# Attention with q and k projected transposed, products of four heads in a row, and the division by the sums moved behind the products

## What was changed

q and k are projected with features on the partitions: the weights are the stationary operand, 256 tokens stream by, twice as many matmuls of half the columns. Their transposes and the splits out of the transposed tile go. Rope then multiplies by cosine and sine tables on VectorE, a DMA swaps neighbouring partitions of the sine product, and GpSimd adds, rounds and subtracts. The stacks are filled in halves, k's now one buffer instead of two. Layer norm's scaling and the split of the attention output go to GpSimd. The softmax weights are transposed undivided; every fourth copy of them out of PSUM goes to VectorE. The value products of four heads are issued together, first all of the first key tile, then all of the second, each head into its own 32 partitions. The inverses of the sums are spread over 32 columns by VectorE, transposed by TensorE, copied by ScalarE, and multiplied onto the outputs by VectorE. The start is written as a prologue for row 0 in place of two empty rows. In the FFN only names change.

```diff
-            def product(b, h):
...
-                nc.tensor.matmul(bank[rows, 0:S], v_sb[:, b.c, 0, h * DH:(h + 1) * DH], probt[:, h % 2, 0:S], start=True, stop=False)
-                nc.tensor.matmul(bank[rows, P:S], v_sb[:, b.c, 1, h * DH:(h + 1) * DH], probt[:, h % 2, S:3 * P],
-                                 start=False, stop=True).then_inc(pv_done, 1)
+            def products(b, g):
...
+                pe.wait_ge(out_scaled, b.count(KT, g - 1))
+                pe.wait_ge(probt_copied_dve, copied_by_dve(b, HG * g))
+                pe.wait_ge(probt_copied_act, copied_by_act(b, HG * g + HG - 1))
                 bank = out_ps[g % 2]
+                for t, (queries, lo) in enumerate(((slice(0, S), 0), (slice(P, S), S))):
+                    for q in range(HG):
+                        h = HG * g + q
+                        nc.tensor.matmul(bank[q * DH:(q + 1) * DH, queries], v_sb[:, b.c, t, h * DH:(h + 1) * DH],
+                                         probt[:, h % 8, lo:lo + queries.stop - queries.start], start=(t == 0), stop=(t == 1))
+                pe.wait_ge(rcp_spread, b.count(HG, g + 1))
+                for t in range(TT):
+                    last = nc.tensor.transpose(bank[:, S + t * P:S + (t + 1) * P], rcp_wide[:, g % 2, t, :], identity[:, :])
+                last.then_inc(pv_done, 1)
...
             def body(b):
                 for s in range(H):
                     score(*b.head(s + 1))
-                    product(*b.head(s - 5))
-                    transpose_probs(*b.head(s - 3))
-                    if s in (3, 5):
-                        transpose("k", b + 1, (s - 3) // 2)
-                    if s in (7, 9):
-                        transpose("q", b + 1, (s - 7) // 2)
+                    transpose_probs(*b.head(s - 2))
+                    if s % HG == HG - 1:
+                        products(*b.group(s // HG - 1))
                     if s in (12, 14):
-                        transpose("x", b + 2, (s - 12) // 2)
+                        transpose_x(b + 2, (s - 12) // 2)
...
+            def project_across(name, b, u, tile):
...
+                for i, (wt, mv, k) in enumerate(steps):
+                    last = nc.tensor.matmul(proj_ps[u][:, tile * S:(tile + 1) * S], wt[:, k, cols], mv[:, k, :],
+                                            start=(i == 0), stop=(i == len(steps) - 1))
```

```diff
+            def rope(name, b, u):
...
+                    pool.wait_ge(rope_swapped[name][u], b.count(32, 32))
+                    nc.gpsimd.tensor_tensor(rope_sum[:, u, :, :], rope_sum[:, u, :, :], rope_swap[:, u, :, :],
                                             ALU.add).then_inc(rope_added[name], 1)
...
+                    nc.gpsimd.tensor_copy(t_hi[name][:, tiles, :], rope_sum[:, u, :, :]).then_inc(rope_added[name], 1)
...
+                    nc.gpsimd.tensor_tensor(t_lo[name][:, tiles, :], rope_sum[:, u, :, :], t_hi[name][:, tiles, :].bitcast(F32),
+                                            ALU.subtract).then_inc(rope_split[name], 1)
...
+            def rope_cos(name, b, u):
...
+                    if name == "q":
+                        dve.wait_ge(rope_split["k"], b.count(2, u + 1))
                     else:
+                        dve.wait_ge(rope_split["q"], b.count(2, u - 1))
+                    dve.wait_ge(projected[name], b.count(2, u + 1))
+                    rope_product(rope_sum, u, cos_sb)
...
+            def swap_pairs(name, b, u):
...
+                    for e in range(2):
+                        sp.dma_start(rope_swap[e::2, u, :, :], rope_sin[1 - e::2, u, :, :]).then_inc(rope_swapped[name][u], 16)
...
+            def scale_out(b, g):     
...
+                nc.vector.tensor_tensor(out_sb[:, g % 2, :], out_ps[g % 2][:, 0:S], rcp_across[:, :],
+                                        ALU.mult).then_inc(out_scaled, 1)
...
-                for t, (lo, hi) in enumerate(((0, P), (P, 3 * P))):
-                    last = nc.vector.tensor_scalar(prob[:, n, lo:hi], prob[:, n, lo:hi], row_rcp[:, n, t:t + 1], None, ALU.mult)
-                last.then_inc(normed, 1)
```

More of the change, by code:

```diff
@@ L33, with __init__, group @@
 class Batch:
-    def __init__(self, j, c):
-        self.j, self.c = j, c
+    def __init__(self, row):
+        self.row, self.c = row, row % 2
     def __add__(self, d):
[L40 to L44, removed]
+        return Batch(self.row + d)
     @property
     def exists(self):
-        return not isinstance(self.j, int) or 0 <= self.row < B
+        return 0 <= self.row < B
     @property
     def is_first(self):
-        return isinstance(self.j, int) and self.row == 0
+        return self.row == 0
     def head(self, h):
-        return self + h // H, h % H
+        return Batch(self.row + h // H), h % H
+    def group(self, g):
+        return Batch(self.row + g // HG), g % HG
     def count(self, per_row, n):
-        value = self.row * per_row + n
-        return max(value, 0) if isinstance(value, int) else value
+        return max(self.row * per_row + n, 0)
     def half_count(self, n):
-        return self.j * n + n
+        return self.row // 2 * n + n
 def each_batch(body):
     for row in range(B):
[L72 to L83, removed]
+        body(Batch(row))
 def attention_phase(nc, x, ctx_t, mask, g_xattn, wq_t, wk_t, wv_t, wo_t, bo, cos, sin, causal, ident, x2_dram):
@@ L198, in attention_phase, with dve_copies, copied_by_dve, copied_by_act @@
         block = ctx.enter_context(nc.Block())
+        def dve_copies(h):
+            return h % HG == 0
+        def copied_by_dve(b, h):
+            return max((b.row * H + h) // HG + 1, 0)
+        def copied_by_act(b, h):
+            n = b.row * H + h
+            return max(n - n // HG, 0)
         @block.sync
@@ L236, in load_mask @@
                 if b.exists:
-                    keys = mask[bass.ds(b.row, 1), :].to_broadcast([P, S])
+                    keys = mask[b.row:b.row + 1, :].to_broadcast([P, S])
                     sp.wait_ge(pad_ready, b.count(1, 0))
                     sp.dma_start(mask_int[:, :], keys).then_inc(mask_loaded, 16)
-            def stack_k(b):
+            def swap_pairs(name, b, u):
                 if b.exists:
[L247 to L253, removed]
@@ L255, in stack_q @@
-            def stack_q(b, u):
-                if b.exists:
[L258 to L266, removed]
+                    sp.wait_ge(rope_read[name], b.count(2, u + 1))
+                    for e in range(2):
+                        sp.dma_start(rope_swap[e::2, u, :, :], rope_sin[1 - e::2, u, :, :]).then_inc(rope_swapped[name][u], 16)
@@ L267, in stack_q, with stack_half @@
+            def stack_half(name, b, u):
+                if b.exists:
+                    sp.wait_ge(rope_split[name], b.count(2, u + 1))
+                    sp.wait_ge(scored, (b + -1).count(H, 8 * u + 8))
+                    parts = {"q": (t_hi["q"], t_hi["q"], t_lo["q"]), "k": (t_hi["k"], t_lo["k"], t_hi["k"])}[name]
+                    dst = stack[name][:, :, :].rearrange("r (t q) s -> r t q s", q=HG)
+                    for block_no, src in enumerate(parts):
                         for q in range(HG):
@@ L280, in body @@
                 load_residual(b + -1)
-                stack_q(b, 1)
-                stack_k(b + 1)
-                stack_q(b + 1, 0)
+                swap_pairs("q", b + 1, 0)
+                swap_pairs("q", b + 1, 1)
+                stack_half("k", b + 1, 0)
+                stack_half("q", b + 1, 0)
                 load_mask(b + 2)
                 store_x2(b + -1)
+                swap_pairs("k", b + 2, 0)
             load_weight(0)
[L288 to L291, removed]
+            load_weight(1)
+            load_x(Batch(0))
+            load_ctx(Batch(0))
+            load_mask(Batch(0))
+            load_weight(2)
+            swap_pairs("k", Batch(0), 0)
+            load_weight(3)
+            body(Batch(-1))
             each_batch(body)
-            body(Batch(B // 2, 0))
+            body(Batch(B))
             sp.wait_ge(x2_stored, 16 * B)
@@ L330, in residual, with split_out @@
                                             ALU.add).then_inc(res_ready, 1)
-            def body(b):
-                rope_add("k", b + 1, 1)
+            def split_out(b, g):
+                if b.exists:
+                    pool.wait_ge(out_rounded, b.count(KT, g + 1))
+                    nc.gpsimd.tensor_tensor(ot_lo[:, g, :], out_sb[:, g % 2, :], ot_hi[:, g, :].bitcast(F32),
+                                            ALU.subtract).then_inc(out_split, 1)
+            def body(b):
+                rope("k", b + 1, 0)
+                split_out(b + -1, 2)
+                rope("k", b + 1, 1)
+                residual(b + -1)
+                rope("q", b + 1, 0)
+                split_out(b + -1, 3)
+                rope("q", b + 1, 1)
+                inverse_std(b + 2)
                 for t in range(TT):
-                    rope_add("q", b + 1, t)
-                residual(b + -1)
```

(207 more changed lines are left out.)

259 lines of the change are left out of this document (112 added, 147 removed).

## The computation

```python
x = x + tanh(g_xattn) * attention(layernorm(x), ctx, ctx, mask)   # rope on q and k, causal, 16 heads of 32
x = x + tanh(g_ffn) * ffn(layernorm(x))                           # silu(x Wg) * (x Wu), then Wd
# attention:
q = apply_rope((Q @ Wq.T).reshape(b, s, 16, 32))    # k the same; v without rope
scores = einsum('bnhd,bmhd->bhnm', q, k) / sqrt(32) # masked, -inf
attn = softmax(scores, axis=-1)
out = einsum('bhnm,bmhd->bnhd', attn, v).reshape(b, s, 512)
return out @ Wo.T + bo
```

## The kernel as it stood

| | before |
|---|---|
| time, median of 3 runs | 2749.78 us (2749.7 to 2750.36) |
| profiled execution, its own time and its span | 2748.78 us, 2747.0 us |
| TensorE, whole span | 2681.7 us, 98% |
| VectorE, ScalarE, GpSimd, whole span | 69%, 45%, 13% |
| mean granted TensorE clock | 0.993 |
| in attention, 400 to 800 us: TensorE, VectorE, ScalarE, GpSimd | 400.0, 329.6, 235.8, 90.7 us |
| DMA share of that stretch | 0.45 |

### Profiler output for the unedited kernel

How to read it: one execution, slowest core, us unless ns; L and a number is a source line. 1 busy time by engine, 2 the same in 40 slices (tenths; PEclk the granted TensorE clock), 3 DMA queues, 4 the chain that set the end, 5 groups by cost and what they waited for, 6 DMA issues and landing times. The chain is left out here.

```text
span 2747.0 us, 49653 instructions
## 1 busy us (share of the span) xinstructions
PE 2681.7 (98%) x16506; PEld 2212.9 (81%) x16506; DVE 1893.3 (69%) x6209; ACT 1248.7 (45%) x3883; POOL 370.8 (13%) x294
## 2 busy tenths in 40 slices
PE   5999999999999999999999889999999999999999
PEld 4777777777777777777777578999999999999998
DVE  5888888888888888888888674555555555555554
ACT  3655556565555656565555562222222222222222
POOL 2212222222212222221222000000000000000000
PEclk9999999999999999999999989999999999999999
DMA  6453534444453444445453340000000000000000
GB/s 166 97 133 97 132 89 118 118 109 128 102 132 92 122 106 112 125 104 133 97 131 73 86 154 32 32 32 32 32 31 32 32 32 32 31 26 30 31 25 31
DMA packets 187007, 223.09 MB, mean 81 GB/s; under 512 B 22912, under 2 KB 142080, under 8 KB 186752
## 3 DMA queue, kind: packets, MB, share of 16 engines
q1 hardware_dynamic: 186752, 219.90, 30.3%
HBM read 85.59 MB, written 33.55 MB: 43 GB/s over the span
## 5 line engine op out<-in xcount | busy, mean ns | idle before, releaser
L568 DVE TENSOR_SCALAR prob<-prob,row_rcp 128x128 f32<-128x128 f32 (+1 forms) x1024 | 451.1, 481 | 149.2 <-PE probt_ps L729 139.3
L373 ACT ACTIVATE probt<-probt_ps 128x384 f32<-128x384 f32 x512 | 251.7, 492 | 606.6 <-PE probt_ps L729 604.9
L1096 PE MATMUL gu_ps<-ffn_xt_hi,ffn_hi 128*128 128x256 f32 x3072 | 500.0, 285 | 8.4 <-issue 5.1
L1006 DVE SCALAR_TENSOR_TENSOR silu<-th,gu_ps 128x256 f32<-128x256 f32 x384 | 161.8, 421 | 492.5 <-ACT th L912 492.5
L912 ACT ACTIVATE th<-gu_ps 128x256 f32<-128x256 f32 x384 | 147.6, 384 | 765.7 <-PE gu_ps L1096 765.7
L1096 PE MATMUL gu_ps<-ffn_xt_lo,ffn_hi 128*128 128x256 f32 x3072 | 492.9, 283 | 0.0
L1096 PEld LDWEIGHTS gu_ps<-ffn_xt_hi,ffn_hi 128*128 128x128 f32 x3072 | 444.2, 190 | 39.1 <-issue 9.4
L363 ACT ACTIVATE prob<-prob,neg_max 128x128 f32<-128x128 f32 (+1 forms) x1024 | 452.4, 446 | 13.2 <-DVE neg_max L551 13.0
L1096 PEld LDWEIGHTS gu_ps<-ffn_xt_lo,ffn_hi 128*128 128x128 f32 x3072 | 423.4, 191 | 0.0
L551 DVE CUSTOM_DVE_ANT_0 prob<-score_ps,mask_sb 128x128 f32<-128x128 f32 (+1 forms) x1024 | 320.1, 348 | 3.4 <-PE score_ps L718 3.4
L744 PE MATMUL out_ps<-probt,v_sb 128*32 128x256 f32 x1024 | 317.4, 391 | 0.0
(11 more groups left out here) (106 smaller groups left out, 4662.4 us busy)
## 6 DMA issues: line engine op xcount, KB each, us to landing
k_stack<-kt_hi SPq DMA_DIRECT2D x256, 128.0 KB, 2.5
q_stack<-qt_hi SPq DMA_DIRECT2D x512, 64.0 KB, 2.7
x_raw<-in_x SPq DMA_DIRECT2D x32, 512.0 KB, 6.0
ctx_raw<-in_ctx_t SPq DMA_DIRECT2D x32, 512.0 KB, 7.2
k_stack<-kt_lo SPq DMA_DIRECT2D x128, 128.0 KB, 2.6
q_stack<-qt_lo SPq DMA_DIRECT2D x256, 64.0 KB, 2.1
res_room<-in_x SPq DMA_DIRECT2D x32, 512.0 KB, 7.0
x_scratch<-res_room SPq DMA_DIRECT2D x32, 512.0 KB, 3.9
```

The costliest lines, as they stand in the source:

```text
L373: nc.scalar.activation(probt[:, h % 2, :], probt_ps[:, 0:3 * P], ACT.Copy).then_inc(probt_copied, 1)
L568: last = nc.vector.tensor_scalar(prob[:, n, lo:hi], prob[:, n, lo:hi], row_rcp[:, n, t:t + 1], None, ALU.mult)
L1006: nc.vector.scalar_tensor_tensor(silu2[:, k % 2, :], th[:, k % 2, :], 1.0, gu_ps[k % 3][:, 0:S], ALU.add, ALU.mult).then_inc(silu_done, 1)
L1096: last = nc.tensor.matmul(gu_ps[k % 3][:, w * S:(w + 1) * S], weights[:, k, w, i * P:(i + 1) * P], xt[:, b.c, i, :], start=(n == 0), stop= ...
```

## Measured

Change in run time: +9.3%.

The changed kernel takes 3002.92 us (median of 3 runs, 3000.1 to 3010.93) against 2749.78 us before: the ratio is 1.0926, 95% interval 1.0893 to 1.0959. It is 253 us slower. The profiled execution took 3002.92 us, its span 3001.1 us.

A forecast was written before the change was run, and what follows sets the result against it. TensorE was taken to bound the attention half; 0.6 + 4.6 - 1.5 = 3.7 us a row, 118 us in all, gave 2632 us, range 2510 to 2730 us, with 0.86 for faster and 0.10 for slower.

The forecast's parts named there:

- TensorE sets the pace of the attention half.: Attention half: TensorE is the limit at 47.9 us a row; work taken from VectorE or ScalarE brings nothing by itself.
- The transposes of q and k go, those of the inverses come, a gain of about 0.6 us a row; splitting the projections in halves costs nothing.: TensorE, attention: 16 transposes a row removed (1.45 us), eight added (about 0.8 us); 256-column projections of q and k cost nothing.
- Products in different quarters overlap, five slots for eight instructions, a gain of 4.6 us a row.: Attention products on TensorE: neighbouring heads overlap in different array quarters, 12.2 us to 7.6 a row; an estimate.
- VectorE may not begin q's second half before k's is through; swap plus operations take some 7 us in a window of two steps of 2.8 us; 1.5 us a row.: Rope of k's second half, swap by DMA then GpSimd: VectorE would stand, TensorE runs a step ahead; 1.5 us a row lost.
- the charge: The 1.5 us a row set against the gains for GpSimd's new rope work after the DMA swap.
- The FFN half stays.: FFN half: its time was expected not to change.

## Review

### Why the prediction was wrong

The main cause of the slower time is that a DMA which three engines wait for was put into one in-order queue behind others. The changed kernel swaps neighbouring partitions of the sine product by DMA; the swap of k's second half stands on SyncE behind 24 stacking copies that take about 0.63 us each to issue. In the row read, it was ready at 790.8 us and issued at 805.7 us; GpSimd, VectorE and TensorE stood for it in turn. With the swaps alone issued from ScalarE's queue the kernel took 2753.84 us instead of 3002.92 us, 249 of the 253 us lost, with the same swaps and the same operations on GpSimd. That run moved all four swaps of a row, eight DMAs; moving the one of k's second half alone to an earlier place on SyncE's queue gained nothing (below), so it is the shared queue that costs the time, and not that one place in it.

Point by point:

- *TensorE sets the pace of the attention half.* Right before, wrong after: it is busy 39.9 us of a 55.4 us row.
- *The transposes of q and k go, those of the inverses come, a gain of about 0.6 us a row; splitting the projections in halves costs nothing.* Right. Two inverse transposes hold the queue 0.20 us (827.42 to 827.62), 0.8 us a row; the 256-column passes start 0.12 us apart (795.15, 795.27), the 512-column ones 0.23.
- *Products in different quarters overlap, five slots for eight instructions, a gain of 4.6 us a row.* The mechanism is right, the size too small: four heads take 0.79 us, a gain of 9.0 us a row (12.2 to 3.2). The Trainium skill, TensorE: Matmul & The Clock Gate, "Why this matters for your kernels", gives a speedup of 2.38 for three tiles of 32 columns each, with 512 columns streaming; here four tiles with 256 and 128 gave 3.85 (4 x 0.76 / 0.79).
- *VectorE may not begin q's second half before k's is through; swap plus operations take some 7 us in a window of two steps of 2.8 us; 1.5 us a row.* The right place and the right chain, but this is the step that failed: TensorE's measured wait for it is 12.8 us a row. From the issue of the swap to the end of GpSimd's three operations it took 6.1 us (805.74 to 811.86), much as counted. Left out was that the swap must first be issued: the change puts it behind two calls of 12 copies each, and it stood there 15.0 us (790.76 to 805.74), a term that the charge put at nothing.
- *The FFN half stays.* Right.

The sum by the measured terms of TensorE: 8.0 us a row less work, 15.5 us a row more waiting, 7.5 us a row more, 240 us in 32 rows, against 253 measured; the other 13 us are not accounted for. The gains by starts make 9.6 us (9.0 + 0.6), but TensorE's busy time fell by 8.0 only. Most of the difference fits the lower clock after each long wait: six passes of 512 columns then take 2.71 us (814.19 to 816.90) instead of 1.48 (820.69 to 822.17). No run tested that by itself.

The gain is not lost for good, but it does not come back by that one move either. With the swaps on ScalarE the next wait took its place: 6.5 us a row before the output projection, whose last input stands on GpSimd behind a load that SyncE issues after the same 24 copies. With GpSimd's addition to the residual moved back as well, the kernel took 2729.08 us, 0.9% faster than before. Then most of TensorE's waits lead to GpSimd's layer norm and its split of the context, and TensorE still stands 6.6 us a row at a granted clock of 0.92 to 0.93. Moving the swap of k's second half forward on SyncE's queue did not help: between the copies the kernel took 3040.28 us, ahead of them 3081.68 us (one run). VectorE's wait fell to 6.4 and 6.7 us a row, but TensorE then stood 9.0 and 8.5 us a row before the output projection, for the load behind the copies. Which order of SyncE and GpSimd would let TensorE run through was not found and stays open; nor was it tested whether a second buffer for k's stack would have kept 12 of the 24 copies out of the way.

### What to carry to other kernels

When a change puts a new DMA between two engines, find its line in the issuing engine's program and add up everything in front of it: issues times their duration, and every wait. A transfer that lands in 2 us can be 15 us late. In a kernel that several in-order queues carry, a wait that is taken away uncovers the next one, so before claiming a gain on the busiest engine read what each of its inputs will wait for; and moving an item forward in such a queue can make another item the late one, as two runs here show.

### What the runs showed of the hardware

- Issuing one of these copies holds SyncE's queue about 0.63 us (2.51 us for four). The Trainium skill, DMA: Bandwidth & Descriptors, "Issuing engines are not separate DMA queues", says that initiating DMAs on several engines saves only the sequencer's time, "which is usually small relative to the DMA itself". Here the measurement decides against "small": one issue is about a third of a copy's 2.0 us to landing, 24 in a row took 16.7 us, and a second queue for a row's four swaps, eight DMAs, was worth 249 us.
- Matmuls of four heads in four different 32-column quarters of the array, in plain float32 with two instructions for each product, held TensorE's queue 0.79 us, where one head alone held it 0.76 us.
- A copy on VectorE between two buffers of SBUF (128x256) took 0.28 us beside an idle GpSimd and up to 2.09 us beside a busy one. The timeline of VectorE in the changed kernel:

```profile
792.55 1.38 DVE L584 COPY rcp_wide<-row_rcp 128x256 f32<-128x256 f32 x1
...
837.90 0.28 DVE L584 COPY rcp_wide<-row_rcp 128x256 f32<-128x256 f32 x1
```

GpSimd was busy from 792.49 to 796.6 us and idle around 837.9 us. Of the 57 such copies from 400 to 1200 us, the 14 that met no instruction of GpSimd all took 0.28 us; the 28 that took 0.49 us or more all met one, and so did 15 that took 0.27 to 0.29. This was seen, not tested, and it lies off the path that set the end.
